# An attention block's value and output projections joined, its f32 product as f16 halves, with new orders on the engines

**Profiler page.** How to read it: one execution, slowest core, us unless ns; L and a number is a source line. 1 busy time by engine, 2 the same in 40 slices (tenths; PEclk the granted TensorE clock), 3 DMA queues, 4 the chain that set the end, 5 groups by cost and what they waited for, 6 DMA issues and landing times.

```text
span 3479.5 us, 75733 instructions
## 1 busy us (share of the span) xinstructions
PE 3400.3 (98%) x25094; PEld 2584.7 (74%) x25094; DVE 3259.7 (94%) x6904; ACT 3076.8 (88%) x7682; POOL 2286.0 (66%) x2070
## 2 busy tenths in 40 slices
PE   5999999999999999999999999999999999999996
PEld 3777777777777777777777777777777777777775
DVE  7999999999999999989999999999999999999885
ACT  4999999899998999989999899998999989999996
POOL 3666666666666666666666666666666666666664
PEclk9999999999999999999999999999999999999998
DMA  4004040040400404013040210403004040040202
GB/s 196 0 0 193 0 178 15 0 193 0 193 0 31 162 0 193 0 70 123 0 193 0 113 81 0 193 0 155 39 0 193 0 193 0 23 170 0 97 0 97
DMA packets 38090, 269.33 MB, mean 77 GB/s; under 512 B 4737, under 2 KB 5250, under 8 KB 5250
## 3 DMA queue, kind: packets, MB, share of 16 engines
q1 hardware_dynamic: 38018, 268.72, 19.5%
HBM read 134.48 MB, written 134.22 MB: 77 GB/s over the span
## 4 chain that ended last, share of the span: by engine, by line
PE 89%; DVE 7%; issue 1%; ACT 1%; POOL 0%; SPq 0%; DMA 0%; DVEq 0%; POOLq 0%; ACTq 0%
PE o_ps L203 24%; PE s_ps L203 19%; PE vf_ps L203 18%; PE t_ps L246 11%; PE q_ps L203 9%; PE k_ps L203 8%; DVE negmax_w L448 1%; DVE o_lo L452 1%; DVE x_sample L487 1%; DVE probsT_w L467 1%; DVE probs_w L429 1%; DVE pieces L373 1%; DVE v L437 0%; ACT q L305 0%; ACT k L308 0%
## 5 line engine op out<-in xcount | busy, mean ns | idle before, releaser
L340 POOL TENSOR_TENSOR probs_w<-probs_w,rsum_w 128x512 f32<-128x512 f32 x512 | 533.1, 1041 | 715.0 <-DVE rsum_w L443 715.0
L203 PE MATMUL o_ps<-probsT_w,v 128*128 128x256 f32 x4096 | 977.6, 381 | 0.5 <-ACT probsT_w L311 0.5
L284 ACT ACTIVATE probs_w<-s_ps,negmax_w 128x256 f32<-128x256 f32 x2048 | 947.6, 493 | 0.0
L203 PEld LDWEIGHTS o_ps<-probsT_w,v 128*128 128x128 f32 x4096 | 735.5, 189 | 206.2 <-ACT probsT_w L311 117.1
L350 POOL TENSOR_TENSOR k_lo<-k,k_hi 128x512 f16<-128x512 f32 x512 | 593.4, 1159 | 414.4 <-DVE k_hi L464 414.4
L448 DVE TENSOR_REDUCE negmax_w<-s_ps 128x2 f32<-128x512 f32 x1024 | 673.3, 679 | 4.0 <-PE s_ps L203 4.0
L305 ACT ACTIVATE q<-q_ps,bq_scaled 128x512 f32<-128x512 f32 x512 | 352.4, 688 | 322.1 <-PE q_ps L203 322.1
L346 POOL TENSOR_TENSOR x_lo<-xn,x_hi 128x512 f16<-128x512 f32 x512 | 596.7, 1166 | 1.6 <-ACT x_hi L296 1.6
L352 POOL TENSOR_TENSOR q_lo<-q,q_hi 128x512 f16<-128x512 f32 x512 | 597.4, 1167 | 0.0
L203 PE MATMUL s_ps<-k_hi,q_hi 128*128 128x256 f16 x2048 | 563.2, 275 | 6.0 <-POOL q_lo L352 5.9
L246 PEld LDWEIGHTS t_ps<-ident,probs_w 128*128 128x128 f32 x4096 | 478.8, 141 | 113.6 <-POOL probs_w L340 13.6
(11 more groups left out here) (67 smaller groups left out, 6856.2 us busy)
## 6 DMA issues: line engine op xcount, KB each, us to landing
x_sample<-in_x SPq DMA_DIRECT2D x128, 1024.0 KB, 7.3
out_x<-x_sample SPq DMA_DIRECT2D x128, 1024.0 KB, 9.4
w_raw<-in_L_conv_wq SPq DMA_DIRECT2D x1, 64.0 KB
w_raw<-in_L_conv_wk SPq DMA_DIRECT2D x1, 64.0 KB
w_raw<-in_L_conv_wv SPq DMA_DIRECT2D x1, 64.0 KB
w_raw<-in_L_conv_wfc SPq DMA_DIRECT2D x1, 64.0 KB
b_raw<-in_L_conv_bq SPq DMA_DIRECT2D x1, 0.5 KB
b_raw<-in_L_conv_bk SPq DMA_DIRECT2D x1, 0.5 KB
```

The lines of the kernel that those rows point to most:

```text
L203: last = nc.tensor.matmul(psum, stationary, moving, start=(n == 0), stop=(n == len(pairs) - 1))
L284: last = nc.scalar.activation(probs[par][w][:, a, :], s_ps[w][:, a * H:(a + 1) * H], ACT.Exp, bias=negmax[w][:, a:a + 1], accum_out=sums[w ...
L340: nc.gpsimd.tensor_tensor(probs[nxt][1][:, :, :], probs[nxt][1][:, :, :], rsum[1][:, :].rearrange("p (a o) -> p a o", o=1).to_broadcast([1 ...
```

**Old kernel.**

- time, median of three runs: 3483.19 us (3481.63 to 3483.22)
- profiled execution: time, span: 3481.28 us, 3479.5 us
- mean granted TensorE clock: 0.996
- busy: TensorE, VectorE, ScalarE, GpSimd: 98%, 94%, 88%, 66%
- chain that ended last, by engine: PE 89%, DVE 7%, issue 1%, ACT 1%
- chain on TensorE: o_ps, s_ps, vf_ps, t_ps, q_ps, k_ps: 24%, 19%, 18%, 11%, 9%, 8%
- ScalarE: o_hi, q_hi, probsT, one each: 848, 629, 588 ns
- VectorE: v, o_lo, probsT copy, one each: 681, 798, 681 ns

**Reference program.**

```python
xn = group_norm(x, groups=32)
q, k, v = (relu(einsum('oc,bchw->bohw', W_, xn) + b_) for q, k, v)   # 1x1 convolutions
attn = softmax(einsum('bwhc,bwgc->bwhg', q, k) / sqrt(C), axis=-1)
out = einsum('bwhg,bwgc->bwhc', attn, v)
return x + relu(einsum('oc,bchw->bohw', wfc, out) + bfc)
```

**Change tried.** The transposed Wfc is multiplied into v: a step makes v in channel-major form (three f16 passes of 512 columns into vf_ps), ScalarE applies bias and relu in f32 (v32), and four f32 matmuls of 128 columns make v Wfc, with the positions on partitions, into the same bank. ScalarE and VectorE split it into f16 halves (fv_hi, fv_lo). The transposed probabilities of both columns lie in one PSUM tensor of two banks; one ScalarE instruction takes their high half, one VectorE instruction the low one, 1024 elements each. The last product is twelve f16 matmuls of 256 columns, and its result is already that of the output projection. The f32 product, the separate output projection and the halves of o go. The queries and keys have two buffers, the projections run two pairs ahead, normalisation four pairs ahead, the rounding of q goes to VectorE, both columns' normalisation to GpSimd, and every engine has a new order within the step. Of the diff below, most removed lines are left out: they stand in the kernel before.

```diff
-LEAD = 3
+LEAD = 4
...
+        pT_hi, pT_lo = (sb(name, [128, PAIR, HALVES, H], F16) for name in ("pT_hi", "pT_lo"))
...
+        q_ps, k_ps, vf_ps, u_ps = bank("q_ps"), bank("k_ps"), bank("vf_ps"), bank("u_ps")
+        q_hw, k_hw, v_hw = (t[:, :].rearrange("c (h w) -> c h w", w=PAIR) for t in (q_ps, k_ps, vf_ps))
+        u_hw = u_ps[:, :].rearrange("c (w h) -> c h w", w=PAIR)
         s_ps = [bank(f"s_ps{w}") for w in range(PAIR)]
...
+        t_ps = ctx.enter_context(nc.psum_tensor("t_ps", [128, PAIR, HALVES, H], F32))
...
+            def qkv_passes(m, n):
+                return [(wT_hi[:, m, :], x_hi[n][:, :, :]), (wT_lo[:, m, :], x_hi[n][:, :, :]),
+                        (wT_hi[:, m, :], x_lo[n][:, :, :])]
             def step(i, par):
...
                 nxt = 1 - par
                 if live(i):
...
+                    wait(pe, q_lo_done, i + 1)
                     wait(pe, k_lo_done, i + 1)
...
                     for w in range(PAIR):
                         wait(pe, exp_done[w], i)
                         for a in range(HALVES):
                             rows = slice(a * 128, (a + 1) * 128)
                             last = product(s_ps[w][:, a * H:(a + 1) * H],
...
+                                           [(q_hi[par][:, rows, w], k_hi[par][:, :, w]),
+                                            (q_hi[par][:, rows, w], k_lo[par][:, :, w]),
+                                            (q_lo[par][:, rows, w], k_hi[par][:, :, w])])
                         last.then_inc(s_in_psum[w], 1)
...
                 if live(i - 1):
...
+                    wait(pe, pT_lo_done, i - 1)
                     for w in range(PAIR):
                         wait(pe, probs_done[w], i)
                         for a in range(HALVES):
                             for b in range(HALVES):
...
+                                last = nc.tensor.transpose(t_ps[:, w, b, a * 128:(a + 1) * 128],
                                                            probs[nxt][w][:, a, b * 128:(b + 1) * 128], ident[:, :])
...
+                    last.then_inc(t_in_psum, 1)
+                if live(i + 2):
+                    wait(pe, x_lo_done, i + 3)
+                    if not live(i):
+                        wait(pe, v32_done, i + 2)
+                    wait(pe, fv_lo_done, i + 1)
+                    product(v_hw, qkv_passes(2, par)).then_inc(v_in_psum, 1)
+                    wait(pe, k32_done, i + 2)
+                    product(k_hw, qkv_passes(1, par)).then_inc(k_in_psum, 1)
+                    wait(pe, q32_done, i + 2)
+                    product(q_hw, qkv_passes(0, par)).then_inc(q_in_psum, 1)
+                if live(i + 1):
+                    wait(pe, v32_done, min(i + 3, N) if isinstance(i, int) else i + 3)
+                    if not live(i + 2):
+                        wait(pe, fv_lo_done, i + 1)
+                    for t in range(PAIR * HALVES):
+                        w, tok = t // HALVES, slice(t % HALVES * 128, (t % HALVES + 1) * 128)
+                        last = nc.tensor.matmul(vf_ps[:, t * C:(t + 1) * C], v32[nxt][:, tok, w], wT[:, 3, :],
+                                                start=True, stop=True)
+                    last.then_inc(fv_in_psum, 1)
                 if live(i - 1):
...
+                    wait(pe, fv_lo_done, i)
+                    wait(pe, res_done, i - 1)
+                    wait(pe, pT_lo_done, i)
                     for w in range(PAIR):
...
+                        last = product(u_ps[:, w * H:(w + 1) * H],
+                                       [(values[nxt][:, w * HALVES + b, :], pT[:, w, b, :]) for b in range(HALVES)
+                                        for values, pT in ((fv_hi, pT_hi), (fv_lo, pT_hi), (fv_hi, pT_lo))])
+                    last.then_inc(u_in_psum, 1)
...
             def step(i, par):
...
                 nxt = 1 - par
+                if live(i):
+                    wait(act, fv_in_psum, i + 1)
+                    wait(act, u_in_psum, i - 1)
+                    nc.scalar.activation(fv_hi[par][:, :, :].rearrange("p t c -> p (t c)"), vf_ps[:, :],
+                                         ACT.Copy).then_inc(fv_hi_done, 1)
+                if live(i - 2):
+                    wait(act, u_in_psum, i - 1)
+                    nc.scalar.activation(u_ps[:, :], u_ps[:, :], ACT.Relu, bias=b_raw[:, 3:4]).then_inc(y_done, 1)
+                if live(i + 3):
+                    wait(act, xn_done, i + 4)
+                    wait(act, q_in_psum, i + 2)
+                    nc.scalar.activation(x_hi[nxt][:, :, :], xn[nxt][:, :, :], ACT.Copy).then_inc(x_hi_done, 1)
                 if live(i - 1):
...
+                    wait(act, u_in_psum, i - 1)
+                    wait(act, t_in_psum, i)
+                    nc.scalar.activation(pT_hi[:, :, :, :].rearrange("p w b h -> p (w b h)"),
+                                         t_ps[:, :, :, :].rearrange("p w b h -> p (w b h)"),
+                                         ACT.Copy).then_inc(pT_hi_done, 1)
                 if live(i + 2):
...
+                    wait(act, v_in_psum, i + 3)
+                    wait(act, fv_in_psum, i + 1)
+                    nc.scalar.activation(v32[par][:, :, :], v_hw, ACT.Relu, bias=b_raw[:, 2:3]).then_inc(v32_done, 1)
+                if live(i):
+                    for w in range(PAIR):
+                        wait(act, max_done[w], i + 1)
+                        wait(act, t_in_psum, i - 1)
+                        wait(act, rsum_done[w], i)
+                        for a in range(HALVES):
+                            last = nc.scalar.activation(probs[par][w][:, a, :], s_ps[w][:, a * H:(a + 1) * H], ACT.Exp,
+                                                        bias=negmax[w][:, a:a + 1], accum_out=sums[w][:, a:a + 1])
+                        last.then_inc(exp_done[w], 1)
+                if live(i + 2):
+                    wait(act, k_in_psum, i + 3)
+                    wait(act, k_lo_done, i + 2)
+                    nc.scalar.activation(k32[:, :, :], k_hw, ACT.Relu, bias=b_raw[:, 1:2]).then_inc(k32_done, 1)
+                    wait(act, q_in_psum, i + 3)
+                    wait(act, q_lo_done, i + 2)
                     nc.scalar.activation(q32[:, :, :], q_hw, ACT.Relu, bias=bq_scaled[:, :],
                                          scale=SCALE).then_inc(q32_done, 1)
...
                 if live(i + 2):
                     wait(pool, x_hi_done, i + 3)
                     nc.gpsimd.tensor_tensor(x_lo[par][:, :, :], xn[par][:, :, :], x_hi[par][:, :, :],
                                             ALU.subtract).then_inc(x_lo_done, 1)
                 if live(i + 1):
                     wait(pool, k_hi_done, i + 2)
...
+                    nc.gpsimd.tensor_tensor(k_lo[nxt][:, :, :], k32[:, :, :], k_hi[nxt][:, :, :],
+                                            ALU.subtract).then_inc(k_lo_done, 1)
                     wait(pool, q_hi_done, i + 2)
...
+                    nc.gpsimd.tensor_tensor(q_lo[nxt][:, :, :], q32[:, :, :], q_hi[nxt][:, :, :],
+                                            ALU.subtract).then_inc(q_lo_done, 1)
+                if live(i):
+                    for w in range(PAIR):
+                        wait(pool, rsum_done[w], i + 1)
+                        nc.gpsimd.tensor_tensor(
+                            probs[par][w][:, :, :], probs[par][w][:, :, :],
+                            rsum[w][:, :].rearrange("p (a o) -> p a o", o=1).to_broadcast([128, HALVES, H]),
+                            ALU.mult).then_inc(probs_done[w], 1)
...
+            def reciprocal_sum(i, w):
+                wait(dve, exp_done[w], i + 1)
+                wait(dve, probs_done[w], i)
+                nc.vector.reciprocal(rsum[w][:, :], sums[w][:, :]).then_inc(rsum_done[w], 1)
             def step(i, par, buf, p, measured=None, statistic=None):
                 nxt = 1 - par
                 static = isinstance(p, int)
...
+                if live(i + 1):
+                    wait(dve, k32_done, i + 2)
+                    nc.vector.tensor_copy(k_hi[nxt][:, :, :], k32[:, :, :]).then_inc(k_hi_done, 1)
+                    wait(dve, q32_done, i + 2)
+                    nc.vector.tensor_copy(q_hi[nxt][:, :, :], q32[:, :, :]).then_inc(q_hi_done, 1)
+                if live(i):
+                    wait(dve, fv_hi_done, i + 1)
+                    nc.vector.tensor_tensor(fv_lo[par][:, :, :].rearrange("p t c -> p (t c)"), vf_ps[:, :],
+                                            fv_hi[par][:, :, :].rearrange("p t c -> p (t c)"),
+                                            ALU.subtract).then_inc(fv_lo_done, 1)
+                if live(i - 2):
+                    behind = static and p < 2
+                    col = (p - 2 + PAIRS if behind else p - 2) * PAIR
+                    place = Xhw[1 - buf if behind else buf][:, :, bass.ds(col, PAIR)]
+                    wait(dve, y_done, i - 1)
```

(152 more changed lines are left out.)

53 lines of the change are left out of this document (2 added, 51 removed).

**Effect.** New time over old: 1.1139, so slower.

The changed kernel takes 3879.03 us (3878.21 to 3879.33), the kernel before 3482.41 us beside it: a ratio of 1.1139, 95% interval 1.1119 to 1.1158. It is slower by 397 us, 0.78 us a pair.

A forecast was written before the change was run, and what follows sets the result against it. The prediction took TensorE as the bound: removing 3.23 us and adding 2.96 us a pair saves 138 us, ending near 3345 us; about 51 us given back to waits makes 3395 us, range 3325 to 3490.

The forecast's parts named there:

- The slacks I estimate there are 0.2 to 0.3 us, so I give back about 0.1 us a pair: At the transpose bank pair and the value bank used twice a step: waits cost TensorE 51 us in all.
- TensorE saves 0.27 us a pair: On TensorE, 3.23 us a pair of work removed against 2.96 us added; 138 us saved in all.
- TensorE alone would end near 3345 us: Whole kernel if only TensorE's work counted, after its 138 us saving and before any waits are given back.
- The strongest way to the slower side: Transposes, ScalarE's copy and VectorE's subtraction do not fit behind projections; TensorE waits 0.4 us a step: 3550 us; slower 0.17.
- ScalarE's estimate: ScalarE's work with the doubled copy and a value activation, two other copies gone: 6.1 to 6.4 us a pair.

**Why the prediction was wrong.**

Forecast was a gain, 3395 us with 3325 to 3490; the kernel took 3879 us, 11.4% more than before.

**The main cause: VectorE's casts and GpSimd's instructions wait for each other, on a closed loop.** With only the two roundings written as a reduction over one element in place of a cast, same place and same result, the kernel fell from 3879 to 3531 us: 348 of the 397 us lost. The cast of k takes 404 to 429 ns in the kernel before, in all 512 pairs, where GpSimd sits waiting for its result (414 us in all). The change moves the rounding of q to VectorE and puts both casts behind the second reciprocal, just when GpSimd is normalising the probabilities or working on x_lo. In three steps of five (300 of 509) the cast of k takes 1.2 to 1.4 us there, and nine times in ten that of q 1.38 behind it; each ends 0.28 to 0.29 us after the GpSimd instruction it found running; fv_lo, behind them, is late, and TensorE stands idle for it 251 us in all ahead of the v projection. In 173 other steps VectorE was ahead: the casts are short, but GpSimd's second normalisation takes over 1.9 us where the first takes 1.04, and TensorE waits 80 us in all for x_lo behind it. With the reductions no normalisation takes over 1.4 us.

Shortening GpSimd's normalisations to 8 of 256 columns, which leaves out the rest, brought the first cast from 923 to 490 ns and the kernel to 3509 us; that run has less of GpSimd's work too, so its time alone would not single out the casts, but their durations do. The Trainium skill says as much (SBUF — State Buffer, "Who interferes with whom"): a cast or tensor_scalar on VectorE can run in a mode that takes the ports it shares with GpSimd, the one that begins first keeps them for its whole instruction, and a reduction never takes them. The traces agree: 0.41 to 0.43 or over 1.2 us for all but three of the changed kernel's 1024 casts, 0.66 to 0.70 us for every one of the reductions.

**The step that failed: "The slacks I estimate there are 0.2 to 0.3 us, so I give back about 0.1 us a pair".** It is about two handoffs: the transposed probabilities, which two engines read before the last product can start, and the value bank, used twice in a step. The prediction gives no working for these slacks and has no term for the casts, although VectorE's fv_lo, which frees the value bank, stands behind them. A duration from the kernel before, 0.42 us for the cast of k, was measured where GpSimd stood idle; it does not hold where GpSimd is at work. At the value bank TensorE stood idle 405 us, 28 us of them at the start, against the 51 us given back; at the other handoff 6.8 us. In the changed kernel's ordinary step the loop of xn, casts, fv_lo, v projection, v32, exponentials and reciprocal closes at 7.53 us; of that the casts' two waits are 0.85 and 0.96 us (1.19 and 1.30 us from start to start, against 0.34 undisturbed).

**"TensorE saves 0.27 us a pair": right in sign, three times too large.** Start to start, the old f32 product took 1.74 us and not 1.91 (its busy time runs on 0.17 us beside the next product), the f32 product with Wfc 1.02 and not 0.95, the twelve f16 matmuls 1.30 and not 1.36. Removed are 0.67 + 0.65 + 1.74 = 3.06 us, added 0.65 + 1.02 + 1.30 = 2.97: 0.09 us, 46 us in all instead of 138. With the reductions in place ordinary steps show it: 6.50 us on TensorE, where the kernel before takes 6.59. The steps that measure the next sample, 20 in each sample, do not: 6.60 us in the mean, 6.61 before.

**"TensorE alone would end near 3345 us" left out the sample's seams.** The new order puts the four pieces of the next sample's group statistics right behind xn, on the same loop: four steps of 7.40, 8.58, 7.66 and 7.28 us in each sample but the last with the reductions, against one of 7.48 and one of 6.68 in the kernel before. Moved into a gap of VectorE, with the reductions kept, the kernel took 3485 us, 1.0009 of the kernel before (0.9999 to 1.0019).

**The strongest way to the slower side named the wrong wait.** The prediction put 0.4 us a step on the chain of transposes, ScalarE's 1024-element copy and VectorE's subtraction. TensorE waited 6.8 us there in the whole run, and with the copy and the subtraction split by column the kernel took 3890 us. ScalarE's estimate held: 3247.4/512 = 6.34 us a pair, inside 6.1 to 6.4.

So the redesign, freed of both losses, only breaks even. With the statistics moved, the 101 ordinary steps inside the first 15 samples (the first few of the run aside) gain 0.08 us each, 8 us in all, while the four steps at each seam take 7.06 us in the mean against 6.83 before, a loss of 14 us in all. What remains open is why the steps that measure the next sample gain nothing; no run took that apart.

**What to carry to other kernels.**

Before moving a cast or a scalar operation on SBUF data to VectorE, look at what GpSimd runs at that moment: its duration in the old profile holds only for the old neighbour. Where the two must overlap, a form with a steady time (here 0.68 us) is worth more than one that is 0.42 us alone and 1.3 us behind GpSimd, above all on a loop that carries from step to step. And take a matmul's cost from start to start, not from its busy time.

**What the runs showed that was not expected.**

- A cast that starts behind a running GpSimd instruction does not slow down in proportion: it ends a fixed 0.28 to 0.29 us after that instruction, however long that one had left: the casts of 1.2 to 1.4 us do so, and so do those of 0.7 to 1.2 us in the run with fv_lo put ahead of them. In the other order GpSimd pays: its normalisation, begun 0.15 to 0.17 us after xn, takes over 1.9 us for 1.04.
- xn, a TENSOR_SCALAR from SBUF to SBUF, goes the same way, and the kernel before showed it already: there it took 706 ns in the mean and ended 0.29 to 0.31 us after GpSimd's x_lo of another pair in 501 of 512 steps; with GpSimd's normalisations cut short in the changed kernel it took 577. In the changed kernel it took 659 ns, and 831 with the casts behind fv_lo; wherever it took 0.65 to 1.3 us there, it ended 0.29 to 0.31 us after a normalisation that was running when it began.
- A reduction over one element, as a rounding of 512 elements, takes 662 to 695 ns in every instance, with GpSimd busy 82% and 84% of the span.
